# One core, a graph layer and a mixture of experts: expert places taken from rows, the routing weights computed between the first expert products, and the last three groups finished in halves

**Profile.** The page is one execution under the profiler, slowest core; times in us unless marked ns, Lnnn a source line. Parts: engine busy times, 40 slices in busy tenths (PEclk is TensorE's granted clock), DMA queues, the critical chain, the costliest instruction groups (busy, mean ns, idle before and its releaser), DMA issues.

```text
span 271.5 us, 6991 instructions
## 1 busy us (share of the span) xinstructions
PE 250.8 (92%) x1782; PEld 214.9 (79%) x1783; DVE 187.6 (69%) x827; ACT 204.0 (75%) x658; POOL 194.6 (72%) x286
## 2 busy tenths in 40 slices
PE   8899999999999999997799999999999999999950
PEld 6467767776666677775568999999999999999950
DVE  3767878888888877778753766655666565656666
ACT  2568899888888888986232768888888888888891
POOL 4455888888888888543400555999999999999972
PEclk9999999999999999999957999999999999999995
DMA  6999982000000000000002433344545444445214
GB/s 194 284 289 259 269 260 68 1 1 2 1 0 2 0 1 5 0 2 0 1 1 72 141 107 118 109 144 142 149 155 155 145 159 123 157 146 163 81 40 115
DMA packets 39070, 27.58 MB, mean 102 GB/s; under 512 B 2427, under 2 KB 36566, under 8 KB 39046
## 3 DMA queue, kind: packets, MB, share of 16 engines
q1 hardware_dynamic: 38912, 27.12, 33.7%
q0 software_dynamic: 96, 0.20, 0.2%
q10 hardware_dynamic: 38, 0.01, 0.0%
HBM read 14.90 MB, written 4.23 MB: 70 GB/s over the span
## 4 chain that ended last, share of the span: by engine, by line
PE 66%; ACT 18%; DVE 8%; issue 5%; DMA 1%; POOL 1%; ACTq 0%; DVEq 0%
ACT prob L463 9%; PE bank_q L1096 6%; PE bank_k L1096 6%; PE bank_p L1096 5%; PE bank_t L1107 5%; PE bank_w L1107 5%; PE bank_y L1096 5%; PE bank_s L1107 5%; PE bank_v L1107 5%; PE bank_q L1015 5%; PE bank_k L1015 5%; PE bank_y L968 5%; ACT rel L473 4%; PE bank_p L960 3%; PE bank_t L960 3%
## 5 line engine op out<-in xcount | busy, mean ns | idle before, releaser
L356 POOL TENSOR_SCALAR xl_res<-x_res,neg_mean,rstd 128x128 f32<-128x128 f32 x122 | 60.3, 506 | 22.8 <-DVE rstd L644 22.8
L425 POOL TENSOR_TENSOR xl_res<-xl_res,b2bc 128x512 f32<-128x512 f32 x15 | 19.1, 1273 | 18.4 <-DMA b2bc<-bias_scratch 18.4
L569 ACT ACTIVATE xl_res<-xl_res,neg_mr,rstd (+1 forms) x62 | 27.7, 513 | 2.6 <-DVE neg_mr L917 2.6
L366 POOL TENSOR_TENSOR score<-score,neg_mask 128x512 f32<-128x512 f32 x15 | 19.1, 1274 | 14.5 <-DVE score L679 14.5
L561 ACT ACTIVATE hT<-bank_k,w_pick 128x128 f32<-128x128 f32 x64 | 18.2, 368 | 10.2 <-PE bank_k L1096 10.2
L561 ACT ACTIVATE hT<-bank_p,w_pick 128x128 f32<-128x128 f32 x64 | 18.2, 368 | 9.8 <-PE bank_p L1096 9.7
L463 ACT ACTIVATE prob<-score,neg_max 128x128 f32<-128x128 f32 x64 | 25.0, 412 | 0.5 <-DVE neg_max L661 0.5
L561 ACT ACTIVATE hT<-bank_q,w_pick 128x128 f32<-128x128 f32 x64 | 18.3, 371 | 8.1 <-PE bank_q L1096 8.1
L960 PEld LDWEIGHTS bank_t<-ident,xl_res 128*128 128x128 f32 x128 | 14.7, 140 | 11.3 <-POOL xl_res L356 5.1
L863 DVE SCALAR_TENSOR_TENSOR xl_res<-bank_v,w_bc,xl_res 128x128 f32<-128x128 f32 x32 | 10.8, 336 | 18.6 <-PE bank_v L1107 18.6
L968 PEld LDWEIGHTS bank_y<-vw,probT 128*128 128x128 f32 x128 | 16.6, 191 | 8.6 <-issue 6.7
(11 more groups left out here) (142 smaller groups left out, 721.1 us busy)
## 6 DMA issues: line engine op xcount, KB each, us to landing
w_pick<-w_sb SPq DMA_DIRECT2D x62, 129.0 KB, 2.0
x_res<-in_x SPq DMA_DIRECT2D x16, 256.0 KB, 5.5
b2bc<-in_adj SPq DMA_DIRECT2D x16, 256.0 KB, 5.4
b2bc<-bias_scratch SPq DMA_DIRECT2D x15, 256.0 KB, 3.5
out<-x_res SPq DMA_DIRECT2D x15, 256.0 KB, 3.4
w_sb<-in_L_ffn_W SPq DMA_DIRECT2D x1, 1024.0 KB, 7.1
out<-x_res SPq DMA_DIRECT2D x2, 128.0 KB, 1.8
wq_sb<-in_L_gnn_Wq POOLq DMA_DIRECT2D x1, 64.0 KB, 3.9
```

The source lines that it names most:

```text
L356: op = nc.gpsimd.tensor_scalar(graph(xl_res, g * G + j), graph(x_res, g * G + j), neg_mean[:, par, n:n + 1], rstd[:, par, n:n + 1], ALU.ad ...
L569: last = nc.scalar.activation(graph(xl_res, g * G + j), graph(xl_res, g * G + j), ACT.Identity, scale=rstd[:, at, j:j + 1], bias=neg_mr[:, ...
```

**Starting point.**

| what | value |
|---|---|
| median of 3 runs | 274.26 us (273.95 to 275.27) |
| the profiled execution | 273.42 us, its span 271.5 us |
| busy: TensorE, ScalarE, GpSimd, VectorE | 92%, 75%, 72%, 69% of the span |
| chain that ended last, by engine | PE 66%, ACT 18%, DVE 8%, issue 5% |
| granted TensorE clock, 40 slices of 6.79 us | 0.9 or more in the first 20, 0.5 and 0.7 in the next two (135.8 to 149.3 us), then 0.9 or more |
| one `hidden` or `experts` of a graph in the chain from 149.8 us on | 0.89 us (8 instructions) |

**Reference program.**

```python
x = x + gnn(layernorm(x), adj)        # masked attention of one head, 128 wide
x = x + ffn(layernorm(x))

def ffn(x, Wr, br, W1, b1, W2, b2, gamma, beta):          # E = 8 experts, F = 256, top 2
    logits = mean(x, axis=1) @ Wr + br                     # one row for each graph
    p = softmax(logits)
    loads = p.sum(axis=0) * N / B                          # over all 64 graphs
    scale = where(loads > capacity, capacity / loads, 1.0)
    p = softmax(p * scale)
    top_w, top_i = top_k(p, 2);  top_w = softmax(top_w)    # the same two experts for all nodes of a graph
    h = gelu(x @ W1[e] + b1[e]);  y = h @ W2[e] + b2[e]
    out = sum(top_w * y over the two experts)
    return layer_norm(out + x, gamma, beta)
```

**Patch.** The two experts of a graph are picked from the weights before the second softmax, and multiplied by the strides as rows, one partition for each graph (`w1_row`, `w2_row`). The registers for graphs 0 to 3 are loaded from those rows; the one-partition tables are filled by DMA for the later groups. The product that spread the places, and two stretches of filler (`WARM[2]`, `WARM[3]`), are gone; the filler `WARM[1]` stays. The weights, the dense weights and the bias rows are computed between the first `hidden` products. W1 of graphs 2 and 3 is moved by DMA, and that of graph 4 ahead of the store of the bias rows. At the end, groups 13 to 15 are finished and stored in halves of two graphs. The last group's root is one GpSimd `pow` in place of ScalarE's Ln and Exp with a Newton step on VectorE, and its scaling is two `scalar_tensor_tensor` per graph with one operand in PSUM; groups 13 and 14 are scaled and added on GpSimd.

```diff
-            at = table[0:1, bass.ds(first * TOP, graphs * TOP)]
+        def load_places(engine, at, stride):
             _, values = nc.values_load_multi_w_load_instructions(
                 at, engines=[engine], min_val=0, max_val=(E - 1) * stride,
                 skip_runtime_bounds_check_because="top-2 of E experts")
             return values
+        def places(engine, table, first, graphs, stride):
+            return load_places(engine, table[0:1, bass.ds(first * TOP, graphs * TOP)], stride)
+        def row_places(engine, rows, b, stride):
+            return load_places(engine, rows[b:b + 1, 0:TOP], stride)
...
+        def half_out(g, n):
+            lo = g * G + n * G // 2
+            return (out.rearrange("b n d -> n b d")[:, lo:lo + G // 2, :],
+                    half(x_res, g, n).rearrange("p (g n) -> p g n", g=G // 2))
...
-            pick(0, G - 1)
+            for j, moved in ((2, first_moved), (G - 1, w1_moved[1])):
+                at = row_places(mybir.EngineType.SP, w1_row, j, W1C)
+                for k in range(TOP):
+                    sp.dma_start(w1_pick[:, j, k, :], w1_sb[:, bass.ds(at[k], W1C)]
+                                 ).then_inc(moved, 16)
+            sp.wait_ge(experts_ready, 2)
+            for table, rows, ready in ((w1_at, w1_row, w1_at_ready), (w2_at, w2_row, w2_at_ready)):
+                sp.dma_start(table.rearrange("p (b k) -> p b k", k=TOP), rows[:, :]).then_inc(ready, 16)
+            sp.wait_ge(w1_at_ready, 16)
+            pick(1, 0)
             sp.wait_ge(bias2_ready, 1)
             sp.dma_start(bias2_dram, bias2[:, :]).then_inc(bias2_out, 16)
             sp.wait_ge(bias2_out, 16)
             load_bias2(1, 1)
-            run_steps(sp, group_step, 1, 6, GROUPS - 2, GROUPS - 1 + STORE_LAG)
...
-            sp.wait_ge(out_done, 16 * (GROUPS + 1))
+            run_steps(sp, group_step, 1, 6, GROUPS - 2, GROUPS - 3 + STORE_LAG)
+            for n in range(2):
+                sp.wait_ge(half_final_ready, n + 1)
+                sp.dma_start(*half_out(GROUPS - 3, n)).then_inc(out_done, 16)
+            for n in range(2):
+                sp.wait_ge(last_final_ready, n + 1)
+                sp.dma_start(*half_out(GROUPS - 1, n)).then_inc(out_done, 16)
+            sp.wait_ge(out_done, 16 * (GROUPS + 3))
...
-                if live(g - 2) and not is_last(g - 2):
+                if live(g - 2):
...
+            root(GROUPS - 2, 0)
+            def scale_half(g, n, count):
+                pool.wait_ge(half_unit, count)
+                u = half(xl_res, g, n).rearrange("p (g n) -> p g n", g=G // 2)
+                nc.gpsimd.tensor_tensor(u, u, repeat(gamma_bc[:, :], G // 2), ALU.mult
+                                        ).then_inc(half_scaled, 1)
+            def add_half(g, n, count):
+                pool.wait_ge(half_scaled, count)
+                pool.wait_ge(shifted, g + 1)
+                nc.gpsimd.tensor_tensor(half(x_res, g, n), half(x_res, g, n), half(xl_res, g, n),
+                                        ALU.add).then_inc(half_final_ready, 1)
+            for n in range(2):
+                scale_half(GROUPS - 3, n, n + 1)
+                add_half(GROUPS - 3, n, n + 1)
+            scale_half(GROUPS - 2, 0, 3)
+            pool.wait_ge(last_var, 1)
+            nc.gpsimd.tensor_tensor(rstd[:, 1, 0:G], var_eps[:, 0:G], neg_half[:, :],
+                                    ALU.pow).then_inc(last_root, 1)
+            add_half(GROUPS - 2, 0, 3)
+            scale_half(GROUPS - 2, 1, 4)
+            add_half(GROUPS - 2, 1, 4)
...
-            act.wait_ge(route_dve, 8)
+            act.wait_ge(route_dve, 7)
+            nc.scalar.activation(r1[:, 3:4], rt[:, 9, 0:1], ACT.Copy, scale=-1.0
+                                 ).then_inc(route_act, 1)
+            act.wait_ge(route_act, 2)
             nc.scalar.activation(rt[:, 5, :], rt[:, 4, :], ACT.Exp, bias=r1[:, 3:4],
-                                 accum_out=r1[:, 4:5]).then_inc(route_act, 1)
-            act.wait_ge(route_dve, 12)
...
+            nc.scalar.activation(r1[:, 6:7], rt[:, 9, 1:2], ACT.Exp, bias=r1[:, 3:4]
+                                 ).then_inc(route_act, 1)
+            act.wait_ge(route_dve, 11)
+            nc.scalar.activation(r1[:, 8:9], r1[:, 7:8], ACT.Exp).then_inc(route_act, 1)
...
-            with act.Fori(1, GROUPS // 2) as i:
+            with act.Fori(1, GROUPS // 2 - 1) as i:
                 group_step(i, 0, True, True)
                 group_step(i, 1, True, True)
-            nc.scalar.preload_act_table_set("natural_log_exp_and_others")
-            group_step(0, GROUPS, False, True)
-            act.wait_ge(ln2_chain, 1)
-            nc.scalar.activation(log_var[:, 0:G], var_eps[:, 0:G], ACT.Ln).then_inc(log_ready, 1)
-            act.wait_ge(log_ready, GUESSES + 1)
-            nc.scalar.activation(rough[:, 0:G], log_var[:, 0:G], ACT.Exp,
-                                 scale=-0.5).then_inc(guess_ready, 1)
-            for j in range(G // 2):
-                unit(GROUPS - 1, j, 1, G // 2 - 1)
+            group_step(0, GROUPS - 2, True, True)
+            group_step(0, GROUPS - 1, True, True, True)
+            nc.scalar.activation(b_q[:, 0:D], gamma_bc[:, :], ACT.Copy).then_inc(gamma_in_psum, 1)
+            for j in range(G):
+                unit(GROUPS - 2, j, 0, True)
+            for n in range(2):
+                act.wait_ge(half_final_ready, 3 + n)
+                act.dma_start(*half_out(GROUPS - 2, n)).then_inc(out_done, 16)
...
-            then(vec.tensor_scalar(rt[:, 2, :], rt[:, 1, :], columns(2), None, ALU.mult))
+            then(vec.tensor_scalar(rt[:, 2, :], rt[:, 1, :], columns(2), CAPACITY / NODES,
+                                   ALU.mult, ALU.mult))
             dve.wait_ge(route_pe, 2)
             then(vec.reciprocal(rt[:, 6, :], b_s[0:GRAPHS, E:2 * E]))
-            then(vec.tensor_scalar(rt[:, 7, :], rt[:, 6, :], CAPACITY / NODES, 1.0, ALU.mult,
-                                   ALU.min))
-            then(vec.tensor_tensor(rt[:, 4, :], rt[:, 2, :], rt[:, 7, :], ALU.mult))
-            then(vec.tensor_reduce(columns(3), rt[:, 4, :], AX.X, ALU.max, negate=True))
-            dve.wait_ge(route_act, 2)
-            then(vec.max(rt[:, 9, :], rt[:, 5, :]))
-            then(vec.max_index(top_at[:, :], rt[:, 9, :], rt[:, 5, :]), False)
-            then(vec.reciprocal(columns(5), columns(4)), False)
-            then(vec.tensor_tensor(columns(6), rt[:, 9, 1:2], rt[:, 9, 0:1], ALU.subtract))
...
-            for table, stride in ((w1_at, W1C), (w2_at, FC * D)):
-                vec.tensor_scalar(table[:, :].rearrange("p (b k) -> p b k", k=TOP),
-                                  b_w[0:1, 0:TOP * GRAPHS].rearrange("p (k b) -> p b k", k=TOP),
-                                  float(stride), None, ALU.mult).then_inc(experts_ready, 1)
...
+            then(vec.scalar_tensor_tensor(rt[:, 4, :], rt[:, 6, :], NODES / CAPACITY, rt[:, 2, :],
+                                          ALU.min, ALU.mult))
+            then(vec.max(rt[:, 9, :], rt[:, 4, :]))
+            then(vec.max_index(top_at[:, :], rt[:, 9, :], rt[:, 4, :]))
+            for table, stride in ((w1_row, W1C), (w2_row, FC * D)):
+                vec.tensor_scalar(table[:, :], top_at[:, 0:TOP], float(stride), None, ALU.mult
+                                  ).then_inc(experts_ready, 1)
             dve.wait_ge(w1_in, 16)
             dve.wait_ge(cols_ready, 2)
...
-            at = pick_places(0, G - 1)
-            pick(0, 0, at)
-            dve.wait_ge(route_pe, 6)
-            vec.tensor_copy(bias2[:, :], b_y[0:GRAPHS, 0:D]).then_inc(bias2_ready, 1)
+            dve.wait_ge(experts_ready, 1)
+            for j in range(2):
+                pick(0, j, row_places(mybir.EngineType.DVE, w1_row, j, W1C))
+            then(vec.tensor_copy(picked[:, TOP:2 * TOP], top_at[:, 0:TOP]), False)
+            dve.wait_ge(route_act, 3)
+            then(vec.reciprocal(columns(5), columns(4)))
+            then(vec.scalar_tensor_tensor(columns(7), columns(6), -1.0, columns(5), ALU.add,
+                                          ALU.mult), False)
+            dve.wait_ge(route_act, 4)
+            then(vec.tensor_scalar(columns(9), columns(8), 1.0, None, ALU.add))
+            then(vec.reciprocal(picked[:, 0:1], columns(9)))
+            then(vec.tensor_tensor(picked[:, 1:2], picked[:, 0:1], columns(8), ALU.mult))
...
+            dve.wait_ge(route_pe, 3)
+            vec.tensor_copy(w_bc[:, :, :], b_t[:, 0:TOP * GRAPHS]
+                            .rearrange("p (k b) -> p k b", k=TOP)).then_inc(experts_ready, 1)
+            dve.wait_ge(route_pe, 4)
+            then(vec.tensor_copy(denseT[:, :], b_s[0:E, 0:GRAPHS]), False)
+            dve.wait_ge(route_pe, 5)
+            vec.tensor_copy(bias2[:, :], b_t[0:GRAPHS, TOP * GRAPHS:TOP * GRAPHS + D]
+                            ).then_inc(bias2_ready, 1)
             dve.wait_ge(first_res_in_psum, 1)
```

(211 more changed lines are left out.)

33 lines of the change are left out of this document (4 added, 29 removed).

**Predicted.** The prediction took TensorE to bound the kernel from the routing to the last expert product, and ScalarE and VectorE after it. Sum: 274.26 - 2.3 (routing) - 2.6 (tail) = 269.4 us, range 267.3 to 272.0 us.

**Effect.** Change in run time: -2.5%.

The changed kernel takes 267.69 us (median of 4 runs, 266.33 to 269.44) against 274.17 us before; the ratio is 0.975 with an interval of 0.9704 to 0.9796, a gain of 6.5 us. The profiled execution, 269.44 us with a span of 267.6 us, is the slowest of its four, so it shows less of the gain than the median does. Some executions of one kernel take 1.5 to 2.3% longer than its fastest; where a figure leaves them out, the text says so.

A forecast was written before the change was run, and what follows sets the result against it.

The forecast's parts named there:

- the routing: From the router's product into the first expert products: earlier expert products gain 2.3 us, between 1.5 and 3.3.
- the tail: After the last expert product: the last addition ends about 266.7 us against 269.28 us, a gain of 2.6 us.
- Routing: how much leaves the chain: On TensorE: spreading product (0.72 us) and two fillers (1.74, 0.63 us) leave, 3.09 us; first `hidden` starts about 5 us earlier.
- Routing: the clock: On TensorE in the routing: if the clock returns no earlier, work moved forward is worth about half; 2.3 us counted.
- The danger named: In the expert loop: bias rows some 4 us later, GpSimd stays behind; losing 5 us gives 274.5 us; chance of slower 0.03.

The follow-up runs named there:

- routing half alone: The change's code up to the expert loop, with the tail of the kernel before: 268.32 us against 273.85 us of the kernel before, ratio 0.9838.
- tail alone: The change's code behind the expert loop, with the routing of the kernel before: 272.11 us against 273.85 us of the kernel before, ratio 0.9952.

**Why the prediction was right, and which terms were mis-sized.**

**The time.** 269.4 us was predicted, with a range of 267.3 to 272.0 us; 267.69 us was measured. The direction and both sources were right: the change gains in the routing and at the end. That the number came so close is in part luck: the routing was put too low (2.3 us, against 4.0 us on its stretch when it was the only change) and the tail too high (2.6 us, against 2.1 us), and the measured time lies 0.4 us above the lower end of the range.

**The main cause.** Most of the 6.5 us comes from the order of the work in the routing. VectorE copies W1 of graph 0 right after the choice and no longer behind the steps for the weights, so the first expert product starts 5.1 us after the router's product instead of 10.7 us, and the small products for the weights and bias rows run between expert products. The timeline of before, where the weight load of the first expert product waits for that copy:

```profile
144.70 0.50 DVE L834 COPY w_pick<-w_sb 128x258 f32 x2 [1.09 <-issue]
...
145.25 1.34 PEld L1096 LDWEIGHTS bank_q<-xlT_res,w_pick 128*128 128x128 f32 x8 [0.15 <-DVE w_pick L834]
```

and of the changed kernel:

```profile
139.37 0.50 DVE L858 COPY w_pick<-w_sb 128x258 f32 x2 [1.32 <-issue]
...
140.26 1.05 PE L1133 MATMUL bank_q<-xlT_res,w_pick 128*128 128x128 f32 x8
```

With the routing half alone the kernel took 268.32 us against 273.85 us, and its trace is 4.0 us shorter between the router's product and the last expert product. With the whole change but those small products put back ahead of the expert products, it took 272.22 us, and that stretch was 126.65 us against 126.15 us before: without the order nothing of the routing's gain is left. Part of that loss is the clock, which then stayed at half until 149 us; with the order kept and the filler ahead of the expert products left out, which put the clock at half until 143 us, the kernel took 268.70 us. TensorE's new order without VectorE's earlier copy was not tried.

**Routing: how much leaves the chain.** The prediction expected the first expert product some 5 us earlier, and it came 5.6 us earlier. But it took three pieces off TensorE's chain, 3.09 us, as what is gained: the product for the places and two fillers. That step failed for the fillers. The chain of waits shows TensorE busy there, but the fillers ran while it would have waited for VectorE's small steps: with both fillers left out of the kernel before, the first expert product came only 0.2 us earlier after the router's product, and the time was 274.51 against 273.85 us. TensorE then waited 1.02 us for VectorE in one place, and the products for the bias rows took 2.00 instead of 1.08 us at the half clock. What could be gained was the whole wait for the chain of small steps, by giving TensorE expert products instead. The product for the places was not left out by itself.

**Routing: the clock.** The prediction said that the work moved forward would run at the half clock if the clock came back no earlier, and be worth about half, and took 2.3 us for the routing. That step failed too: the clock came back earlier. Before, the granted clock rose to 2.4 GHz by 143 us and was back at 1.2 GHz from 146 to 149 us, after the run of small products with pauses; the first three expert products took 1.60, 1.71 and 1.23 us. In the changed kernel TensorE goes from the filler straight into expert products; the clock is 0.97 of full from 140 to 143 us and 1.00 after, and the same three took 0.89, 0.89 and 1.10 us. So the term adds up otherwise: 5.6 us earlier start, less some 2.0 us of weights and bias products that now stand between expert products (0.42 + 0.15 + 0.37 us, and 1.08 us in the trace of the routing half alone), plus 1.7 us for the clock on those three (4.54 - 2.88), 5.3 us in all. Of that 4.0 us reach the last expert product in the trace of the routing half alone; most of the rest is there three expert products behind small ones that took 1.09 instead of 0.89 us, and a wait of 0.33 us for W1 of graph 2. The 1.7 us are what the clock cost in one execution of the kernel before: with the old routing and the new tail the profiled execution had the full clock from 143 to 149 us, so it is no fixed part of the gain. The Trainium skill, "TensorE: Matmul & The Clock Gate", section "What's actually happening", says that half rate is the default state and activity lifts it; the changed kernel with the filler ahead of the expert products left out agrees, where the first three of them, after a pause of 3.1 us, took 5.24 us.

**What was given back.** The danger named, bias rows that come later so that GpSimd falls behind, did occur, but cost 1 to 2 us in these traces and not 5. In the profiled execution of the changed kernel the store of the bias rows landed after 3.45 us, W1 of graph 7 was queued behind it, and TensorE stood still for 1.37 us; there the routing's gain is 2.4 us, close to the prediction, for another reason. With W1 of graph 7 moved ahead of the store the kernel took 267.76 us, no better: VectorE then waited 2.40 us for GpSimd's addition of the bias rows. Both waits hang on the late bias rows. Why the store took 1.8 us in the trace of the routing half alone and 3.45 us here is not settled; it was not tried.

**Tail.** 2.6 us were predicted; 2.1 us were measured, 8.72 against 10.82 us from the start of the last expert product to the end. The tail alone took 272.11 against 273.85 us. The mechanism held: the root takes one `pow` of 1.02 us, and the chain through ScalarE, with its table load of 1.28 us, is gone. The chain of waits of the changed kernel from 256 us on is GpSimd alone, and its half operations end the kernel: 265.30 us, 1.0 us after VectorE. They were counted at half of 1.27 us and took 0.72 us each, which for the three behind the `pow` is 0.26 of the 0.5 us that the tail fell short; the rest is in handovers and the last store.

**What the PSUM operand is worth.** Before, two tiny VectorE operations of the root (4 elements for each partition) took 0.99 and 1.11 us beside GpSimd's operations on whole groups. The timeline of before:

```profile
264.11 1.26 POOL L389 TENSOR_TENSOR xl_res<-xl_res,gamma_bc 128x512 f32<-128x512 f32 x1 [0.35 <-ACT xl_res L569]
...
264.39 0.99 DVE L910 TENSOR_TENSOR newton_t<-rough 128x4 f32<-128x4 f32 x1 [0.61 <-ACT rough L596]
...
265.45 1.26 POOL L397 TENSOR_TENSOR x_res<-x_res,xl_res 128x512 f32<-128x512 f32 x1
265.62 1.11 DVE L915 SCALAR_TENSOR_TENSOR rstd<-newton_t,rough 128x4 f32<-128x4 f32 x1
```

Each ends with GpSimd's operation (265.37 and 266.71 us), so VectorE stood still until GpSimd was done. In the changed kernel four operations of 128 columns with one operand in PSUM took 1.12 us together while GpSimd added and scaled. The Trainium skill, "SBUF — State Buffer", section "SBUF: two separate sides", says that a VectorE operation with two SBUF inputs and a GpSimd operation that reads SBUF lock each other out for the whole instruction; both traces agree. That these operations would have been held up with both operands in SBUF was not tried.

**What to carry to other kernels.**

A chain of waits that shows an engine busy with filler doesn't show what bounds the stretch: look at when the operands of the next real product are ready, and fill the wait with real work of the next stage, as soon as the first indices are known. Filler is worth keeping where the engine would else be idle just before the real work, since it pays for the clock; it bought 2.4 us on the first three products here (2.88 against 5.24 us), of which the time of the kernel shows no more than 1.0 us, within the scatter of its runs. And follow what an earlier start leaves behind: here the bias rows, which SyncE stores and loads in one queue with the weights, became the next wait.

**What the runs showed of the hardware that was not expected.**

- A run of small products with short pauses, with filler between them, did not always hold the clock: it was at 2.4 GHz from about 143 us and back at 1.2 GHz from 146 to 149 us in the kernel before, although TensorE counts as busy in all of that time. In the profiled execution of the tail alone, with the same routing, it held at 2.4 GHz from 143 to 152 us; what decides between the two is not known.
- One store of 32 KB from SBUF to DRAM took 1.8 to 1.9 us to land in six of the eight profiled executions, and 3.45 and 3.28 us in the other two (the changed kernel, and that with W1 of graph 7 moved ahead); the runs of the changed kernel lie between 266.33 and 269.44 us.
- A GpSimd operation on half of the columns took 0.72 us where the whole took 1.27 us, more than half.
